# Four adjacency buffers in place of two, and step 0's output sums placed after the ranking

### What is the reference?

```python
S = S + jnp.eye(n, dtype=X.dtype)
Rf = S / jnp.clip(S.sum(axis=1, keepdims=True), 1e-12)
Rb = S / jnp.clip(S.sum(axis=0), 1e-12)[:, None]
Xf, Xb, Xa = (X, X, X)
Z = jnp.zeros_like(X)
for s in range(STEPS):
    A = _adj_from_feats(Xa, W1, W2, W3)
    Xf = Rf @ Xf
    Xb = Rb @ Xb
    Xa = A @ Xa
    Z = Z + (Xf @ U1[s] + Xb @ U2[s] + Xa @ U3[s])
Y = X + Z
# then a layer norm of Y with gamma and beta, and the residual x
```

### What was edited?

The adjacency parts get four buffers, one for each part of a tile, with one semaphore each. A load then waits for the use of the part four before it instead of two before it. SyncE issues all four loads of a slot's first tile at the slot's head, and those of the second tile after the stores of the attention output. In step 0, `finish` on VectorE moves from ahead of the first window's ranking to behind it, just before `first_guess`; in step 1 it stays where it was. The scratch memory reserved for software-issued DMA is set to 1024.

```diff
--- before.py
+++ after.py
@@ -101,7 +101,7 @@
         q_ls = w[:, 2 * CHUNK:4 * CHUNK].bitcast(F32R).rearrange("p (i n) -> p i n", i=2)
         k_hs = w[:, 4 * CHUNK:5 * CHUNK].bitcast(F32R)
         junk = sb("junk", [P, NP], BF16)
-        slab = [sb(f"slab{i}", [P, PART_BLOCKS, P]) for i in range(2)]
+        slab = [sb(f"slab{i}", [P, PART_BLOCKS, P]) for i in range(PARTS)]
         qh = [sb(f"qh{a}", [P, P], F32R) for a in range(TILES)]
         ql = [sb(f"ql{a}", [P, P], F32R) for a in range(TILES)]
         pt = [sb(f"pt{i}", [P, CHUNK]) for i in range(2)]
@@ -195,7 +195,7 @@
         prep_lo = sem("prep_lo")
         q_stored = [sem(f"q_stored{i}") for i in range(2)]
         q_loaded = [sem(f"q_loaded{a}") for a in range(TILES)]
-        slab_loaded = [sem(f"slab_loaded{i}") for i in range(2)]
+        slab_loaded = [sem(f"slab_loaded{i}") for i in range(PARTS)]
         slab_used = sem("slab_used")
         cols_added = [sem(f"cols_added{i}") for i in range(2)]
         lg_done = sem("lg_done")
@@ -336,11 +336,11 @@
                     def load_slab(a, p):
 
                         n = PARTS * per_tile(step, g + 1, a) + p
-                        wait(sp, slab_used, n - 1)
+                        wait(sp, slab_used, n - PARTS + 1)
                         j, blocks = SLAB[p]
-                        sp.dma_start(slab[p % 2][:, 0:blocks, :],
+                        sp.dma_start(slab[p][:, 0:blocks, :],
                                      adjt[bass.ds(TILES * (g + 1) + a, 1), :, j:j + blocks].rearrange("t p b n -> p (t b) n")
-                                     ).then_inc(slab_loaded[p % 2], 16)
+                                     ).then_inc(slab_loaded[p], 16)
 
                     if begin:
                         for a in range(TILES):
@@ -349,8 +349,8 @@
                             wait(sp, lg_done, NC * (per_tile(step, g + 1, a) - TILES + 1))
                             sp.dma_start(qh[a][:, :].bitcast(F32), q_hi[bass.ds(t, 1)].rearrange("t p n -> p (t n)")).then_inc(q_loaded[a], 16)
                             sp.dma_start(ql[a][:, :].bitcast(F32), q_lo[bass.ds(t, 1)].rearrange("t p n -> p (t n)")).then_inc(q_loaded[a], 16)
-                        load_slab(0, 0)
-                        load_slab(0, 1)
+                        for p in range(PARTS):
+                            load_slab(0, p)
                     if step and end and (not isinstance(g, int) or g >= 2):
                         store_out(g - 2)
                     if end:
@@ -366,10 +366,8 @@
                                 wait(sp, y_done, TILES * (g - 1) + a - TILES + 1)
                                 sp.dma_start(xres[a], x3[bass.ds(t, 1)].rearrange("t p d -> p (t d)")).then_inc(part_loaded[a], 16)
                     if begin:
-                        for a in range(TILES):
-                            for p in range(PARTS):
-                                if a or p >= 2:
-                                    load_slab(a, p)
+                        for p in range(PARTS):
+                            load_slab(1, p)
                     if end:
                         for a in range(TILES):
                             t = TILES * (g - 1) + a
@@ -530,7 +528,7 @@
 
                             wait(pe, gr_ready, per_tile(step, g + 1, a) - TILES + 1)
                             for p, (first, blocks) in enumerate(SLAB):
-                                pe.wait_ge(slab_loaded[p % 2], 16 * (PARTS // 2 * per_tile(step, g + 1, a) + p // 2 + 1))
+                                pe.wait_ge(slab_loaded[p], 16 * (per_tile(step, g + 1, a) + 1))
                                 for b in range(blocks):
                                     j = first + b
                                     if step:
@@ -538,7 +536,7 @@
                                         dst = sg[a][:, :].rearrange("p (c d) -> p c d", c=2)
                                     else:
                                         rhs, dst = feat[:, j, 0:D + 1], sg[a][:, 0:D + 1]
-                                    last = pe.matmul(dst, slab[p % 2][:, b, :], rhs, start=j == 0, stop=False)
+                                    last = pe.matmul(dst, slab[p][:, b, :], rhs, start=j == 0, stop=False)
                                 last.then_inc(slab_used, 1)
                             if step == 0:
                                 own = feat[:, bass.ds(TILES * (g + 1) + a, 1), 0:D + 1].rearrange("p t d -> p (t d)")
@@ -1065,6 +1063,8 @@
                             dve.drain()
                             dve.tensor_tensor(T["open"][:, :], T["open"][:, :], T["need"][:, :], ALU.min)
                         dve.drain()
+                        if first and end and step == 0:
+                            finish()
                         if first and begin:
                             dve.wait_ge(e_ready, per_tile(step, g + 1, TILES))
                             together(first_guess())
@@ -1245,7 +1245,7 @@
                             collect(a)
                             if begin:
                                 row_max(a)
-                        if end:
+                        if end and step:
                             finish()
                         window(True)
                         with dve.While(more):
@@ -1281,7 +1281,7 @@
         "gamma": np.asarray(L0_gnn_gamma), "beta": np.asarray(L0_gnn_beta),
         "ident": np.eye(P, dtype=np.float32),
     }
-    nc = bacc.Bacc("TRN2", target_bir_lowering=False, num_devices=1)
+    nc = bacc.Bacc("TRN2", target_bir_lowering=False, num_devices=1, dynamic_dma_scratch_size=1024)
     sent, aps = {}, []
     for name in _INS:
         a = np.ascontiguousarray(arrays[name])
```

### What did one profiled run look like?

How to read it: one execution, slowest core, us unless ns; L and a number is a source line. 1 busy time by engine, 2 the same in 40 slices (tenths; PEclk the granted TensorE clock), 3 DMA queues, 4 the chain that set the end, 5 groups by cost and what they waited for, 6 DMA issues and landing times.

```text
span 2628.9 us, 31611 instructions
## 1 busy us (share of the span) xinstructions
PE 2112.5 (80%) x8594; PEld 1488.5 (57%) x8594; DVE 2048.6 (78%) x5675; ACT 1248.7 (47%) x1710; POOL 127.1 (5%) x171
## 2 busy tenths in 40 slices
PE   2759995989999989146898999595999999999555
PEld 1447774777777777033346646363565566566244
DVE  1388888778888877851688888888898889889883
ACT  3445553555555555014355665353655655655321
POOL 1010000000000000000000000000000000000001
PEclk9989997999999999568999999797999999999877
DMA  5443441554444433003220221111112211211100
GB/s 123 118 118 88 109 109 58 121 120 92 112 111 107 111 91 83 10 2 106 82 79 14 60 58 41 47 33 40 49 38 58 58 40 46 72 42 37 33 17 21
DMA packets 94434, 181.01 MB, mean 69 GB/s; under 512 B 8832, under 2 KB 54336, under 8 KB 94272
## 3 DMA queue, kind: packets, MB, share of 16 engines
q1 hardware_dynamic: 86784, 135.07, 17.7%
q0 software_dynamic: 7488, 44.31, 8.8%
HBM read 158.89 MB, written 20.45 MB: 68 GB/s over the span
## 4 chain that ended last, share of the span: by engine, by line
DVE 37%; PE 37%; issue 10%; DVEq 6%; ACT 5%; DMA 4%; SPq 0%; ACTq 0%; POOL 0%; POOLq 0%
PE ax L464 15%; PE sg L541 9%; DVE w L866 6%; DVE e L1161 5%; DVE found L1014 5%; DVE w L1010 3%; PE tr L444 3%; DVE negmax L820 3%; DMA slab<-in_adjt 3%; DVEq L805 2%; PE op L513 2%; PE lg L477 2%; PE lg L478 2%; ACT pt L607 1%; DVEq L1012 1%
## 5 line engine op out<-in xcount | busy, mean ns | idle before, releaser
L541 PE MATMUL sg<-feat,slab 128*128 128x257 f32 (+1 forms) x2704 | 898.3, 489 | 41.3 <-DMA slab<-in_adjt 41.2
L541 PEld LDWEIGHTS sg<-feat,slab 128*128 128x128 f32 x2704 | 508.5, 190 | 416.7 <-issue 320.4
L698 ACT ACTIVATE junk<-e,minus_t 128x3327 bf16<-128x3327 f32 x144 | 442.4, 3072 | 236.8 <-DVE minus_t L859 150.3
L444 PE MATMUL tr<-ident,e 128*128 128x128 f32 x1352 | 206.5, 280 | 271.4 <-DVEq L1179 155.5
L634 ACT ACTIVATE e<-lg 128x512 f32<-128x512 f32 (+1 forms) x364 | 204.0, 566 | 445.8 <-PE lg L478 445.2
L607 ACT ACTIVATE pt<-tr 128x512 f32<-128x512 f32 (+1 forms) x442 | 238.2, 556 | 292.2 <-PE tr L444 292.0
L464 PE MATMUL ax<-xa,pt 128*128 128x256 f32 x1352 | 337.4, 393 | 49.2 <-ACT pt L607 49.2
L444 PEld LDWEIGHTS tr<-ident,e 128*128 128x128 f32 x1352 | 171.1, 145 | 318.4 <-DVEq L1179 123.7
L464 PE MATMUL ax<-feat,pt 128*128 128x256 f32 x1352 | 328.9, 385 | 6.9 <-ACT pt L607 6.9
L866 DVE SCALAR_TENSOR_TENSOR w<-e,tx 128x3327 f32<-128x3327 f32 x84 | 309.5, 3684 | 7.6 <-issue 0.6
L464 PEld LDWEIGHTS ax<-xa,pt 128*128 128x128 f32 x1352 | 253.7, 197 | 86.7 <-ACT pt L607 36.1
(11 more groups left out here) (248 smaller groups left out, 1859.7 us busy)
## 6 DMA issues: line engine op xcount, KB each, us to landing
slab<-in_adjt SPq DMA_DIRECT2D x104, 448.0 KB, 3.4
xa<-in_adjt POOLq DMA_DIRECT2D x52, 832.0 KB, 8.6
slab<-in_adjt SPq DMA_DIRECT2D x104, 384.0 KB, 3.2
part_dram<-part SPq DMA_DIRECT2D x26, 256.0 KB, 4.0
part<-part_dram SPq DMA_DIRECT2D x26, 256.0 KB, 3.0
xa<-in_x SPq DMA_DIRECT2D x1, 3328.0 KB, 15.5
qh<-q_hi SPq DMA_DIRECT2D x52, 64.0 KB, 2.7
ql<-q_lo SPq DMA_DIRECT2D x52, 64.0 KB, 2.9
```

The source lines that it names most:

```text
L444: last = pe.transpose(tr[i][:, b * P:(b + 1) * P], s, ident[:, :])
L541: last = pe.matmul(dst, slab[p % 2][:, b, :], rhs, start=j == 0, stop=False)
L698: act.activation(junk[:, 0:N], es[a][:, 0:N], fn, bias=minus_t[:, a:a + 1], accum_out=into[:, a:a + 1]).then_inc(probed, 1)
```

### How fast was the old version?

| | before |
|---|---|
| time, median of 3 runs | 2630.84 us (2630.23 to 2631.69) |
| the profiled execution's own time | 2630.55 us |
| its span | 2628.9 us |
| TensorE matmul busy | 2112.5 us, 80% |
| VectorE busy | 2048.6 us, 78% |
| ScalarE busy | 1248.7 us, 47% |
| stretch 110 to 1015 us (most of step 0) | TensorE busy 781.35 of 905 us, VectorE 728.81 us |
| stretch 1330 to 2470 us (most of step 1) | TensorE busy 1029.92 of 1140 us, VectorE 1007.59 us |
| adjacency part loads by SyncE | 208, of 448 or 384 KB; median 3.4 and 3.2 us from issue to landing |

### What happened to the run time?

About level: a run takes 0.20% more time than it did.

| | before | changed |
|---|---|---|
| time, median | 2629.92 us (12 runs, 2627.32 to 2632.26) | 2635.02 us (12 runs, 2633.38 to 2637.48) |
| ratio, 95% interval | | 1.0020 (1.0011 to 1.0029) |
| the profiled execution's own time; its span | 2630.55 us; 2628.9 us | 2634.64 us; 2633.0 us |
| TensorE matmul busy | 2112.5 us | 2116.5 us |
| VectorE busy | 2048.6 us | 2047.3 us |

What follows compares the result with a forecast made beforehand. The prediction took VectorE to bound step 1, and in step 0 the path from TensorE's start through ScalarE's exponentials to first guess and filtering. Terms: 2630.8 - 3 + 5 = 2632.8 us; predicted 2632 us, range 2620 to 2642.

Steps and rivals of the forecast that it cites:

- within 0.2%: Whole kernel: verdict that the time stays within 0.2% of before, chance 0.54, against faster 0.24 and slower 0.22.
- Step 1 of the network gains nothing: Step 1: VectorE sets the pace and the change touches nothing it waits for, so no gain expected.
- Most of the slab waits should go: Step 0, TensorE: four buffers remove nearly all of 32.2 us of waits for adjacency parts, about 2.9 us a group.
- little of it should reach the end: Step 0: TensorE's next group also needs VectorE's kept weights, which come at about the same time as the parts.
- The moved sums only move a wait: Step 0, VectorE: saves a 3.60 us wait, but 8 us later it waits anyway, 0.80 us, for ScalarE's exponentials.
- three more such starts, 5 us: Step 0 group starts: TensorE's small idle pieces merge, its clock falls, three more starts lose time, 5 us in all.
- the price of one start: Step 0, head of a group's path: 1.7 us lost to the clock, read from a start after 3.12 us idle.
- The start at 590.81 us: Step 0: TensorE idle 2.21 us for kept weights before; with 2.9 us added, 5.1 us idle forecast.
- TensorE-led starts gain 3 us in all: Step 0 starts: each gains between 0 and 2.9 us, estimated 0.5 us in about six, 3 us in all.
- The strongest rival that I had named: VectorE-ScalarE path looser than read, two thirds of slab waits come off, near 2609 us; only faster overall given, 0.24.

### Why was the prediction right, and where it was off?

I predicted 2632 us (2620 to 2642), a small loss as the likeliest time, and "within 0.2%" as the likeliest verdict. The kernel takes 2635.02 us against 2629.92 us, 0.2% slower (interval 0.11 to 0.29%). The mechanism of the loss was the forecast one. That the time came within 3 us of the forecast is in part luck: the clock cost 13.3 us where I had put 5, and gains of about the same size that I had not forecast stood against it.

**The main cause of the loss is TensorE's clock.** With four buffers TensorE no longer waits a microsecond at a time for adjacency parts (32.2 us in 39 waits before, none in the list after). But the start of its next group is set by VectorE's kept weights, so it arrives earlier and waits in one piece: 3.71 us or more ahead of each of the eleven groups that were compared (those of step 0 with attention passes and a next group). After such a piece it resumes at half clock (granted 0.53 in the first 3.08 us behind one start, 0.97 over the next 7.20 us). This lies at the head of the path that sets the group's length (attention passes, output parts, exponentials, first guess, filtering). That stretch took 52.4 to 52.6 us before in eight groups and takes 53.5 to 55.1 us in them now; over all eleven the growth is 13.3 us. The granted clock in the first 10 us of it was 1.00 in these eight groups before and 0.68 to 0.85 after. With the idle time filled by six useless matmuls (2.75 us), TensorE did more work and the kernel took 2625.19 us, 9.8 us less. The stretch was back at 52.4 to 52.6 us, and the clock at 1.00, in the seven groups where the filler left 1.1 to 1.5 us idle, and stayed long in the two where 5 to 6 us were left.

Step by step:

- *Step 1 of the network gains nothing, since VectorE sets the pace there and no slab is waited for.* It held, up to small shifts: between the first guesses at 1355.40 and 2438.92 us of the kernel before lie 1083.5 us, and between the same two of the changed one (1363.92 and 2445.10 us) 1081.2 us. 1.8 us of these 2.3 come from two shorter waits of VectorE for which the profile names no releaser (3.57 to 2.26 us and 4.06 to 3.55 us).
- *Most of the slab waits should go, and little of it should reach the end, as the kept weights come at about the same time.* It held. Measured from the first guess before it, each of the four starts at which TensorE had come last now comes 0.0 to 0.7 us sooner, 1.4 us in all, where 32.2 us of waits went.
- *The moved sums only move a wait.* It held in eleven groups: with the buffers alone VectorE waited 38.0 us ahead of the sums and 10.2 us ahead of the first guess; with the sums moved too, 49.0 us ahead of the first guess. It failed in the twelfth. The last group of step 0 has no first guess to wait for, and there the sums held up VectorE's ranking, by 3.8 us with four buffers and 2.5 us with two. This term was missing. With the four buffers in both, the move took 5.4 us off (2640.46 to 2635.02 us). With two buffers the move and the smaller scratch together gave 2624.44 us, also 5.4 us less than before, but in the profiled execution the 2.5 us were used up again before step 1 began, so there the source of the 5.4 us stays open.
- *Idle pieces become one, and the clock falls after it: "three more such starts, 5 us".* The mechanism was right, and so was the price of one start: I had taken 1.7 us, and the eight starts cost 13.7 us, 1.7 us each (the three others gave 0.4 us back). The term of the sum was mis-sized by its count: eight starts, not three. I had added 2.9 us to the old idle times and counted three starts. The start at 590.81 us was to have 5.1 us idle; its counterpart had 8.40 us, 2.4 us of it from a longer wait of VectorE without a named releaser. And the starts that TensorE had led, with no idle time ahead of them, had 3.7 to 4.1 us, as the adjacency work without waits ended that much ahead of VectorE; the clock fell behind all of them too.
- *TensorE-led starts gain 3 us in all.* They gave 1.4 us; but the first two slots of the schedule, which have no attention passes, gave 3.6 us that I hadn't counted: there VectorE waited for the adjacency sums, 4.95 us before and 1.88 us after, and the first attention passes start at 196.51 us in place of 200.12.
- Not forecast at all: two of VectorE's waits without a named releaser, right behind the loop over its further windows, grew by 2.4 and 0.5 us. They are longer in all three traces with four buffers; the cause stays open.

Up to the last first guess of step 0 the account closes: -3.6 us at the beginning, +13.3 us for the clock, +1.2 us between first guesses and starts (2.9 us of the waits without a named releaser, less 1.4 us at the starts that TensorE had led and 0.3 us in small shifts). That is +10.9 us, as the traces have it (1015.31 against 1004.41 us). Behind it the changed kernel regains 6.8 us (+4.1 us at the end of the span): 2.3 us up to step 1's first guess, where the moved sums gave 2.7 us in the last group, 2.3 us in step 1, and 2.1 us in the last stretch. In that stretch, from the last first guess of step 1 to the end, the profiled execution of before took 190.0 us and those of the four other kernels (the changed one, the buffers alone, the sums alone, the whole change with the filler) 187.6 to 187.9 us. The difference lies behind all of the kernel's work: the last output had landed 2.9 us before the end of the span in the kernel before, and 0.5 to 0.6 us before it in the other four. What these four have in common is the smaller scratch memory; with one trace of each kernel and no run of the scratch alone, chance can't be told from it. These 2.1 us hide a part of the loss in the profiled pair.

The strongest rival that I had named, a looser path of VectorE and ScalarE that lets two thirds of the slab waits come off (2609 us), did not happen. The path was as tight as the rows had it: in seven of the eight groups ahead of which TensorE was idle for 2.21 us or less, the 52.4 us from its start to the first guess repeat to 0.1 us.

### What carries over to other kernels?

Before a wait is removed from an engine that isn't the last to arrive, look at what its idle time turns into: many pieces of a microsecond cost TensorE's clock nothing here, while one piece of 3.7 us or more cost 1.0 to 2.7 us at each of eight restarts, at the head of the path that bounds the loop. If the piece can't be avoided, work that nobody needs may be worth its place in it. And judge a move within a loop at the loop's first and last passes too; the moved sums paid in one pass of twelve, the last, 3.8 us there with four buffers, where the whole change lost 5.1 us net.

### What did the hardware show that I had not expected?

How narrow the margin was, and that it isn't a fixed one. Over the five traces, the groups that began after 1.50 us idle or less took 52.35 to 52.61 us to the first guess, and those after 3.12 us or more took 53.45 to 55.22 us. In between lie three starts: after 2.21 us idle, in the kernel before, the stretch was 52.41 us; with the sums moved alone it was 54.01 us after 2.05 us and 54.06 us after 2.36 us. In the first 10 us behind them the granted clock was 1.00, 0.83 and 0.83. The mean granted clock of the span followed: 0.929 before and with the sums alone, 0.919 with the four buffers, 0.926 with the filler.
